# A joint three-layer pipeline with fewer steps per tile, small DMAs for the neighbours' step sizes, and a new order on three engines

**Profile.** One profiled execution on the slowest core, in us unless ns is written; L12 is line 12 of the kernel. 1 busy time (PEld: TensorE's weight loads), 2 busy tenths in 40 slices (PEclk: granted clock), 3 DMA queues, 4 the chain that ended last, 5 costly groups with the idle time before them and its releaser, 6 DMA issues.

```text
span 1176.9 us, 32370 instructions
## 1 busy us (share of the span) xinstructions
PE 1105.6 (94%) x11270; PEld 854.1 (73%) x11300; DVE 888.5 (75%) x2931; ACT 676.9 (58%) x1677; POOL 480.9 (41%) x584
## 2 busy tenths in 40 slices
PE   4888999999999999998899989999888999999998
PEld 3766766666666666665577768887777888889998
DVE  3777888888877787633688889997788999945554
ACT  2346777777777767765344468887454666622221
POOL 3665555555554444411344443332335454311110
PEclk9978999999999999999999999999998999989999
DMA  9100000000000000000000000000000000000000
GB/s 341 65 1 1 2 1 2 2 1 2 1 2 2 1 2 1 2 1 1 1 1 2 1 2 3 3 3 2 2 2 2 3 3 3 3 6 20 15 20 19
DMA packets 10465, 16.06 MB, mean 14 GB/s; under 512 B 578, under 2 KB 8771, under 8 KB 9923
## 3 DMA queue, kind: packets, MB, share of 16 engines
q1 hardware_dynamic: 10306, 14.00, 3.4%
HBM read 11.90 MB, written 2.10 MB: 12 GB/s over the span
## 4 chain that ended last, share of the span: by engine, by line
PE 77%; DVE 6%; issue 5%; POOL 5%; ACT 3%; DVEq 0%; ACTq 0%; POOLq 0%
PE banks L752 9%; PE banks L760 7%; PE banks L1449 5%; PE banks L1463 5%; PE banks L771 4%; PE banks L790 4%; PE banks L1436 4%; PE banks L1422 3%; PE banks L1827 3%; PE banks L1807 3%; PE banks L1809 2%; PE banks L1202 2%; POOL hidd L672 2%; PE banks L1177 2%; PE banks L781 2%
## 5 line engine op out<-in xcount | busy, mean ns | idle before, releaser
L170 POOL TENSOR_TENSOR rstd<-var,minus_half 128x1 f32<-128x1 f32 x192 | 107.1, 558 | 256.4 <-DVE var L163 256.4
L752 PE MATMUL banks<-context,AT 128*128 128x128 f32 x1024 | 140.8, 282 | 3.6 <-ACT B L402 2.2
L752 PEld LDWEIGHTS banks<-context,AT 128*128 128x128 f32 x1024 | 127.7, 194 | 9.6 <-issue 8.3
L760 PE MATMUL banks<-B,context 128*64 128x512 f32 x512 | 126.7, 610 | 3.5 <-ACT pack_l_att L813 2.2
L863 POOL TENSOR_TENSOR E<-E,a_rinv 128x512 f32<-128x512 f32 x64 | 66.6, 1062 | 113.6 <-DVE a_rinv L858 113.6
L1515 ACT COPY PT<-banks 128x512 f32<-128x512 f32 x128 | 74.6, 583 | 51.7 <-PE banks L1449 51.6
L834 DVE TENSOR_REDUCE a_rmax<-banks 128x8 f32<-128x512 f32 x64 | 44.2, 692 | 70.9 <-PE banks L771 70.9
L804 ACT COPY T<-banks 128x512 f32<-128x512 f32 x128 | 75.0, 587 | 39.1 <-PE banks L752 39.0
L192 DVE SCALAR_TENSOR_TENSOR residual<-banks,tanh_gates,residual 128x128 f32<-128x128 f32 x128 | 43.1, 337 | 71.6 <-PE banks L1835 54.8
L1386 POOL TENSOR_TENSOR Kd<-QK,pack_others 128x512 f32<-128x512 f32 x64 | 67.2, 1050 | 72.6 <-DVE rmax L1577 70.1
L672 POOL TENSOR_TENSOR hidd<-hidd,f_u 128x512 f32<-128x512 f32 x64 | 81.6, 1275 | 31.4 <-DVE f_u L663 28.8
(11 more groups left out here) (233 smaller groups left out, 3000.9 us busy)
## 6 DMA issues: line engine op xcount, KB each, us to landing
pack_others<-in_others SPq DMA_DIRECT2D x1, 3485.0 KB, 13.1
residual<-in_x SPq DMA_DIRECT2D x8, 256.0 KB, 6.3
context<-in_ctxT SPq DMA_DIRECT2D x8, 256.0 KB, 7.0
pack_l_att<-in_l_att SPq DMA_DIRECT2D x1, 2048.0 KB, 14.4
out_x<-residual SPq DMA_DIRECT2D x16, 128.0 KB, 1.8
pack_l_ffn<-in_l_ffn SPq DMA_DIRECT2D x1, 1664.0 KB, 9.4
pack_first<-in_first SPq DMA_DIRECT2D x1, 324.0 KB, 3.0
row_biases<-in_row_biases SPq DMA_DIRECT2D x1, 1.0 KB
```

The costliest lines, as they stand in the source:

```text
L170: self.nc.gpsimd.tensor_tensor(n.rstd[t % 2][:, :], n.var[t % 2][:, :], minus_half[:, :], ALU.pow).then_inc(n.rstd_done, 1)
L752: last = self.nc.tensor.matmul(self.psM[j % 2][:, h * P:(h + 1) * P], self.k["AT"][:, 4 * j + h, :], self.core.ctx(t), start=True, stop=True)
L760: last = self.nc.tensor.matmul(self.psM[m % 2][64 * j:64 * j + 64, :], self.core.ctx(t)[:, 64 * b:64 * b + 64], self.k["B"][:, j, q4:q4 + ...
```

**Starting point.**

| what | value |
| --- | --- |
| time, median of 3 runs | 1178.47 us (1177.41 to 1179.59) |
| profiled execution: time, span | 1178.73 us, 1176.9 us |
| TensorE busy in the span | 1105.6 us (94%) |
| VectorE busy | 888.5 us (75%) |
| ScalarE busy | 676.9 us (58%) |
| GpSimd busy | 480.9 us (41%) |
| TensorE busy from 0 to 30 us, from 30 to 60 us | 13.02 us, 25.26 us |
| TensorE's share of the chain that ended last | 77% |

**Computes.**

```python
# attention 0: one head of 128 over pairs of sequences, causal
attn = softmax(where(causal, q @ k.T * scale, -inf)); out = attn @ v
# ffn 0: quantised products around a convolution over neighbouring tokens
def bit_linear(x, w): return act_quant(x) @ weight_quant(w).T   # act_quant: one step size per token
h = bit_linear(x, w1)                    # 128 -> 512
h = depthwise_conv1d(h, conv_w, conv_b)  # 3 taps: previous, own, next token
out = bit_linear(silu(h), w2)            # 512 -> 128
# attention 1: 16 heads of 64 against the context
out = softmax(q @ k.T / 8) @ v; out = einsum('bqhd,hde->bqe', out, Wo)
```

**Patch.** The lags become 4 for each of A, F and B. F then starts at step 3 instead of 6, B at step 6 instead of 12, and the later layers follow six steps earlier. Hops of one tile that lay in successive steps now lie in one step: A's transposes, query projection, scores, maximum and exponent in step 3; F's products, taps, tanh, silu, step size and rounding in step 3 too; the rest in step 4. B's T projections no longer wait for the transposed x. The shift products, their copies and the shift matrices are gone; four small DMAs per tile move the step sizes to the neighbouring partitions. On TensorE the transposes stand first in a step. VectorE does the silu after A's maximum, B's maxima and sums come before the statistics of the next tiles, and the next ffn's VectorE work comes before the front's. Core of the diff (both orders of each engine, cut):

```diff
-L0_FFN = {..., "l0_convw": [P, 4, HID], "shift": [P, 2, P]}
+L0_FFN = {..., "l0_convw": [P, 4, HID]}
 class Attention0 / Ffn0 / Attention1:
-    LAG = 7 / 7 / 5
+    LAG = 4 / 4 / 4
 class Ffn0:
     def transpose_x(self, pe, t):
...
-        for j in range(2):
-            last = self.nc.tensor.matmul(self.psBeside[:, j:j + 1], self.k["shift"][:, j, :],
-                                         self.steps[:, t % 4:t % 4 + 1], start=True, stop=True)
-        last.then_inc(self.beside_done, 1)
+    def load_beside(self, sp, t):
+        p, step, loaded = t % 2, self.steps[:, t % 4:t % 4 + 1], self.beside_loaded[t % 2]
+        sp.wait_ge(self.round1, 4 * t + 2)
...
+        for a in (0, SEQ):
+            sp.dma_start(self.beside[p][a + 1:a + SEQ, 0:1], step[a:a + SEQ - 1, :]).then_inc(loaded, 16)
+            sp.dma_start(self.beside[p][a:a + SEQ - 1, 1:2], step[a + 1:a + SEQ, :]).then_inc(loaded, 16)
 class Attention1:
     def project_t(self, pe, t, j):
-        if j == 0:
-            pe.wait_ge(self.n.xT_done, t + 1)
...
     def scores(self, pe, t):
+        pe.wait_ge(self.n.xT_done, t + 1)
 def front(...), new order of tensor (a3 = tile of A at lag 3, and so on):
+        F.transpose_x(pe, f3); A.S.x_transpose(pe, a3, ...); B.S.x_transpose(pe, b3, ...)
+        B.project_t(pe, b3, 0); B.project_t(pe, b3, 1); F.product(pe, f3, 0)
...
+        A.project_q(pe, a3); B.project_t(pe, b3, 2); F.product(pe, f3, 1)
+        B.transpose_p(pe, b4, 0); B.project_t(pe, b3, 3)
...
+        A.transpose_p(pe, a4); A.project_v(pe, a4); F.transpose_q(pe, f4)
+        F.product(pe, f3, 2); B.transpose_p(pe, b4, 1)
...
+        A.scores(pe, a3); A.values(pe, a4); F.down(pe, f4)
+        B.project_u(pe, b3, 0 to 3); B.scores(pe, b3)
...
+        B.values(pe, b4)
 new order of scalar:
+        F.copy_x(act, f3); A.copy_x(act, a3); B.copy_x(act, b3)
+        B.copy_t(act, b3, 0); B.copy_t(act, b3, 1); A.copy_q(act, a3)
+        B.copy_t(act, b3, 2); B.copy_p(act, b4, 0); B.copy_t(act, b3, 3)
+        A.copy_pv(act, a4); F.copy_q(act, f4); B.copy_p(act, b4, 1)
+        B.copy_u(act, b3, 0); A.exponent(act, a3); B.copy_u(act, b3, 1); F.tanh(act, f3)
+        B.copy_u(act, b3, 2); B.copy_u(act, b3, 3); F.quantise(act, f3)
...
+        B.exponent(act, b3, 0 and 1)
 vector:
-        F.tap(dve, f4, 0); F.silu_and_step(dve, f5); F.tap(dve, f4, 1); F.tap(dve, f4, 2)
+        F.tap(dve, f3, 0); F.tap(dve, f3, 1); F.tap(dve, f3, 2); A.inverse(dve, a4)
...
-        A.residual(dve, a7); F.residual(dve, f7); A.maximum(dve, a5)
+        A.residual(dve, a4); F.residual(dve, f4); A.maximum(dve, a3)
+        F.silu_and_step(dve, f3)
         ln_norm, step_of_x, round_x and whole_x of the tiles at lag 2
-        A.inverse(dve, a6); bn_first, bn_second, bn_third of the tiles at lag 1
-        B.maximum_and_difference(dve, b4); B.sums(dve, b4); B.residual(dve, b5)
+        B.maximum_and_difference(dve, b3); B.sums(dve, b3); B.residual(dve, b4)
+        bn_first, bn_second, bn_third of the tiles at lag 1
 gpsimd:
-        B.divide(pool, b5); F.add(pool, f4); ln_pow of the tiles at lag 1
+        B.divide(pool, b4); ln_pow of the tiles at lag 2; F.add(pool, f3)
 build, sync: x and context are loaded three chunks ahead, one more behind each load_beside
+            for t in range(NT):
+                first.load_beside(sp, t)
+                if t < 5:
+                    load(t + 3)
...
 build, vector:
+            order = [f1, first, a2, f2, a3, f3]
-                for layer in layers:
+                for layer in order:
```

More of the change, by code:

```diff
@@ L202 @@
 FIRST = {"ident": [P, P], "l0_wqT": [P, P], "l0_wkT": [P, P], "l0_wv": [P, P], "causal": [P, P], "gates": [P, 8]}
-L0_FFN = {"l0_w1T": [P, CH, P], "l0_w2T": [P, CH, P], "l0_convw": [P, 4, HID], "shift": [P, 2, P]}
+L0_FFN = {"l0_w1T": [P, CH, P], "l0_w2T": [P, CH, P], "l0_convw": [P, 4, HID]}
 L1_ATT = {"l1_" + n: [P, PAIRS, P] for n in ("wqT", "wkT", "wvT", "wo")}
@@ L442 @@
 class Attention0:
-    LAG = 7
+    LAG = 4
     def __init__(self, core, k, start):
@@ L563, in __init__ @@
         self.psXI = psX[:, 3 * P:4 * P].bitcast(BF16)[:, 0:P]
-        self.psBeside = psX[:, 4 * P - 2:4 * P]
         self.psQT = psX[:, 2 * P:4 * P].bitcast(BF16)
         self.psH, self.psOut = core.bank[4], psO[:, 2 * P:3 * P]
[L567 to L572, removed]
+        self.xi_done, self.prod_done, self.tap_done, self.add_done, self.round1, self.th_done, self.g_done, \
+            self.round2, self.gm_done, self.q2_done, self.qtr_done, self.qT_done = (S.sem(n) for n in (
+                "xi_done", "prod_done", "tap_done", "add_done", "round1", "th_done", "g_done",
+                "round2", "gm_done", "q2_done", "qtr_done", "qT_done"))
+        self.beside_loaded = [S.sem(f"beside_loaded{n}") for n in range(2)]
     def fill(self, pool):
@@ L576, in fill @@
             self.nc.gpsimd.memset(self.xs[p][:, 0:P + 2:P + 1], 0.0).then_inc(self.core.filled, 1)
+            self.nc.gpsimd.memset(self.beside[p][:, :], 0.0).then_inc(self.core.filled, 1)
     def transpose_x(self, pe, t):
@@ L580, in transpose_x @@
         self.nc.tensor.transpose(self.psXI, self.xi[t % 2][:, :], self.k["identb"][:, :]).then_inc(self.n.xtr_done, 1)
-        for j in range(2):
-            last = self.nc.tensor.matmul(self.psBeside[:, j:j + 1], self.k["shift"][:, j, :],
-                                         self.steps[:, t % 4:t % 4 + 1], start=True, stop=True)
-        last.then_inc(self.beside_done, 1)
+    def load_beside(self, sp, t):
+        p, step, loaded = t % 2, self.steps[:, t % 4:t % 4 + 1], self.beside_loaded[t % 2]
+        sp.wait_ge(self.round1, 4 * t + 2)
+        if t == 0:
+            sp.wait_ge(self.core.filled, FILL_F0)
+        if t >= 2:
+            sp.wait_ge(self.tap_done, 3 * t - 3)
+        for a in (0, SEQ):
+            sp.dma_start(self.beside[p][a + 1:a + SEQ, 0:1], step[a:a + SEQ - 1, :]).then_inc(loaded, 16)
+            sp.dma_start(self.beside[p][a:a + SEQ - 1, 1:2], step[a + 1:a + SEQ, :]).then_inc(loaded, 16)
     def product(self, pe, t, j):
@@ L618, in copy_x @@
         self.nc.scalar.copy(self.xs[t % 2][:, 1:P + 1], self.psXI).then_inc(self.n.xT_done, 1)
-        if t >= 2:
-            act.wait_ge(self.tap_done, 3 * t - 3)
-        self.nc.scalar.copy(self.beside[t % 2][:, :], self.psBeside).then_inc(self.beside_copied, 1)
     def copy_q(self, act, t):
@@ L652, in tap @@
         if j == 0:
-            dve.wait_ge(self.beside_copied, t + 1)
+            dve.wait_ge(self.beside_loaded[p], 64 * (t // 2 + 1))
             if t == 0:
@@ L722 @@
 class Attention1:
-    LAG = 5
+    LAG = 4
     def __init__(self, core, k, later, start, before):
@@ L744, in project_t @@
     def project_t(self, pe, t, j):
-        if j == 0:
-            pe.wait_ge(self.n.xT_done, t + 1)
-            if t == 0:
-                pe.wait_ge(self.later.copied, self.later.GROUPS)
+        if t == 0 and j == 0:
+            pe.wait_ge(self.later.copied, self.later.GROUPS)
         if 8 * t + j >= 2:
@@ L879, in front @@
     B = Attention1(core, k, later, F.start + F.LAG - 1, F)
-    SUMS, LATER, SCALE, SPLIT = 3, 8, 18, 20
+    SUMS, LATER, SCALE, SPLIT = 2, 6, 18, 20
     def at(layer, g, lag):
@@ L885, in at, with wait_through @@
         return t if 0 <= t < NT else None
-    def wait_through(eng, sem, layer, g, lag):
+    def wait_through(eng, sem, layer, g, lag, each=1):
         n = through(g, layer.start, lag)
         if n:
-            eng.wait_ge(sem, n)
+            eng.wait_ge(sem, each * n)
     def tensor(pe, g):
-        t4, t5 = at(B, g, 4), at(B, g, 5)
-        f4 = at(F, g, 4)
+        a3, f3, b3 = at(A, g, 3), at(F, g, 3), at(B, g, 3)
+        a4, f4, b4 = at(A, g, 4), at(F, g, 4), at(B, g, 4)
         if g == SUMS + 1:
@@ L896, in tensor @@
             quant.total(pe)
[L897 to L928, removed]
+        wait_through(pe, A.v_copied, A, g - 1, 4)
@@ L929, in tensor @@
+        wait_through(pe, F.qT_done, F, g - 1, 4)
+        if f3 is not None:
+            F.transpose_x(pe, f3)
+        if a3 is not None:
+            A.S.x_transpose(pe, a3, k["ident"], out=A.psXT)
+        if b3 is not None:
+            B.S.x_transpose(pe, b3, k["ident"])
+        if b3 is not None:
+            B.project_t(pe, b3, 0)
+            B.project_t(pe, b3, 1)
+        if f3 is not None:
+            F.product(pe, f3, 0)
+        wait_through(pe, F.n.xT_done, F, g, 3)
         wait_through(pe, A.n.xT_done, A, g, 3)
@@ L930, in tensor @@
         wait_through(pe, B.n.xT_done, B, g, 3)
[L931 to L938, removed]
-        if f4 is not None:
[L941 to L959, removed]
-            for m in range(4):
[L961 to L967, removed]
@@ L968, in tensor @@
-        if LATER <= g < LATER + later.GROUPS:
-            later.multiply(pe, g - LATER)
+        if a3 is not None:
+            A.project_q(pe, a3)
+        if b3 is not None:
+            B.project_t(pe, b3, 2)
+        if f3 is not None:
```

(209 more changed lines are left out.)

**Forecast.** The prediction took VectorE's in-order step with its added waits, about 18.5 us, to bound the changed kernel: 1178 + 96 + 15 - 35, about 1250 us. It predicted 1245 us, between 1165 and 1290.

**Outcome.** Run time went up by 3.3%.

The changed kernel takes 1217.18 us (median of four runs, 1216.44 to 1218.61) against 1179.03 us before: a ratio of 1.0329 with a 95% interval of 1.0313 to 1.0346, about 38 us slower. The first fence is the page of the profile after: the span, the busy times, the two groups that answer to the earlier trace rows, and the two groups with the largest waits of F.

What follows compares the result with a forecast made beforehand.

Steps and rivals of the forecast that it cites:

- The sign and the mechanism: Whole kernel: slower, chance 0.77, through added waits inside VectorE's in-order step, the moved silu waiting for its own tile's tanh.
- the longer and fuller steps: Joint pipeline: about 29 steps, each 3.3 us longer, add 96 us; more steps being full adds some 15.
- the shorter start: Ramp: layer 1 starts seven steps earlier; with the lighter steps, 35 us credited.
- a faster kernel: Whole kernel: if the waits overlap across steps, TensorE still sets the pace, about 1125 us; chance of faster 0.20.
- A full step (A, F and B all at work) of about 18.5 us: Joint pipeline: VectorE's 12.6 us plus its waits make about 18.5 us, 3.3 us longer; TensorE waits for the first tap.
- the wait of tap 2: VectorE's step: tap 2 waits behind half a probability transpose, a T projection and small work, about 2.2 us.
- The wait for the tanh: VectorE after the maximum: ScalarE first copies two U groups and does an exponent, about 2.5 us.
- that of tap 1: VectorE's step: with the silu moved away, tap 1 waits about 0.7 us bare.
- the sums: VectorE's step: 0.5 us counted for sums.
- VectorE's own work: VectorE in a full step: about 12.6 us of work without waits.
- The small DMAs cost nothing: Small DMAs: they start many microseconds before their tap and cost nothing.
- TensorE sets the pace before; the shift products are worth 18 us if it goes on doing so: TensorE: sets the 15.18 us step before; removing two shift products saves 0.55 us a tile, some 18 us over 32.

**Why the prediction held, and which terms were off.**

The forecast was a loss, 1245 us with 1165 to 1290 as the range; measured were 1217.18 us. The sign and the mechanism were right; the size was not: 66 us of loss forecast, 38 measured. The mechanism was the one named: on VectorE, which works in program order, the silu moved from a place where its tanh had long been there (done at 286.4 us for a silu at 294.25 us of the timeline before) to a place in the same step as its own taps, and VectorE stands still until the tanh comes. The main cause of the outcome is that wait, 2.10 us in each full step. With it taken away (the silu read the tanh of the tile before, all else as in the change), the kernel took 1162.42 us, faster than the 1179 before. With the tanh moved ahead of two copies on ScalarE the wait fell to 1.04 us and the time to 1189.40 us. With the silu put back between two taps, one step later, the time was 1171.43 us.

Part of the nearness is luck: the longer and fuller steps were put at 111 us (96 and 15) and cost 60.6, the shorter start was put at 35 us and gave 22.0, so that 13 of the 50 us too much on one side were made up by the other. The range, 125 us wide, also held a faster kernel.

Point by point:

- *A full step (A, F and B all at work) of about 18.5 us, 3.3 longer than before.* It is 16.99 us, 1.8 longer than the 15.19 of before. Each term was seen, and the sizes were off. The largest error is the wait of tap 2, put at 2.2 us: it is 1.35 us. I added up rows of TensorE's work between two products; part of it runs beside tap 1. The wait for the tanh was put at 2.5 us and is 2.10, that of tap 1 at 0.7 and is 0.49, the sums at 0.5 and are 0.66. VectorE's own work was put at 12.6 us and is 12.4 (16.99 - 4.60), mainly since the silu became 0.39 us shorter, as told below. The five corrections make 1.5 us, the whole difference.
- *About 29 longer steps, 96 us, and 15 us for more full steps.* From B's first tile on, 24 steps lost 48.8 us together and the last seven 11.7 us. Of the 24, the first 20, full in both kernels, lost 1.9 us each (303.48 us before, 341.67 after). The last four lost 2.7 each, since before they were without A and after they are full. The last seven are longer for the same reason: A and F now run beside more of B's last tiles, and VectorE is busy for 59.95 us there instead of 44.23.
- *35 us for the shorter ramp.* It gave 22.0 us. The start still has waits, such as 7.5 us on TensorE for the sums of F's weights: up to B's first scores TensorE was idle for 35.5 us in the kernel after (84.71 - 49.24), against 29.6 us before (106.66 - 77.05).
- *The small DMAs cost nothing.* Right: VectorE waited 2.4 us for one in the whole run, at the first tile. The four of a tile, 0.7 us each on their queue, were issued from 442.43 to 445.4 us in one full step, and the tap that reads them began at 448.99.
- *TensorE sets the pace before; the shift products are worth 18 us if it goes on doing so.* The first half was right: in a full step of before TensorE is busy for 14.97 of 15.18 us, and the chain of waits leaves it for 2.0 us only. The second half, on which the sum did not rest, was wrong. Put into the kernel before by themselves (ScalarE's copy of the shift products goes with them), the DMAs took away 0.56 us of TensorE's work per tile and made an undisturbed step 0.20 us shorter, 2.6 us over 24 steps and about 5 us in all. The step that the prediction left out is the second loop: VectorE up to tap 1, then TensorE from the third product to the scores, 15.00 us, which takes over as soon as TensorE has 0.2 us less to do. TensorE's busy share does not tell the two apart. It is 14.77 of 15.00 us with the second loop in charge, 98.5%, against 98.6 before. The Trainium skill says of matmul busy time, on the page "Perfetto Trace Analysis", section "Identifying the Most-Contended Engine", that it "is not a good measure of how close you are to roofline", because of the pipelining. This case agrees: the busy time of a full step is 14.97 us before and 14.97 after, although the shift products are gone.

**What to carry to other kernels.**

When hops of one tile are packed into one step of a software pipeline, add up, for each engine that works in program order, its own work in a step and every wait inside it for a result of the same step; here VectorE's sum, 12.4 and 4.6 us, was the new step, while TensorE's busy share was 88%. Look also for the second-longest loop: it says how much of a saving on the longest one can be kept, here 0.2 us of 0.56. A consumer whose chain crosses two other engines can be worth putting one step behind its producer: here the silu between two taps, one step later, turned a loss of 38 us into a gain of 8. Its steps were no shorter than those of the first kernel; the gain is what was kept of the shorter start.

**What the runs showed of the hardware.**

The silu has two inputs in SBUF. In a full step of before it starts at 294.25 us and takes 1.08 us; after, it takes 0.69. GpSimd is at work beside it only before (timeline of GpSimd):

```profile
292.74 2.05 POOL L863 TENSOR_TENSOR E<-E,a_rinv 128x512 f32<-128x512 f32 x2 [3.46 <-DVE a_rinv L858]
294.74 1.72 POOL L672 TENSOR_TENSOR hidd<-hidd,pack_l_ffn 128x512 f32<-128x512 f32 x1
```

The scaling of B's exponents (`E`), begun before the silu, runs on for 0.54 us of it, and the silu is 0.4 us longer. The length of the silu follows that overlap from tile to tile: 0.75 us with 0.20 us of it, 0.86 with 0.32, 1.08 with 0.54. The first addition of the next tile (`hidd`) begins while the silu runs, and it is the addition that is longer then: 1.72 us, where it takes 1.27 after, with no silu beside it. A silu at 65.28 us of before has the addition beside it (from 65.57 us, 1.52 us long) and no scaling of E, and takes 0.68 us: it is not held up.

So the one that starts later is held up, and the first is spared. The Trainium skill, on the page "SBUF — State Buffer", section "Summary: rules for kernel authors", has it so for a VectorE instruction with two SBUF inputs and a GpSimd instruction that reads SBUF: the second to issue is blocked fully until the first has finished. The trace agrees. GpSimd's spans are rough, and no run put the two apart on purpose.
